# Decays of one state of each pair in PSUM, the edge weights in the bank of C's copies, and a new order inside a slot

### Which function is being tuned?

```python
proj = (x @ gat_w.T).reshape(n, NH, FOUT)
s_src = jnp.sum(proj * gat_a_src, -1)
s_tgt = jnp.sum(proj * gat_a_tgt, -1)
e = jax.nn.leaky_relu(s_src[src] + s_tgt[tgt], 0.2)
exp_e = jnp.exp(e - jnp.max(e))
...
agg = jax.ops.segment_sum(proj[src] * attn[:, :, None], tgt, num_segments=n)
...
dA = jnp.exp(dt[:, :, None] * A)
dBx = (dt * xc)[:, :, None] * Bm[:, None, :]
def step(h, t):
    dA_t, dBx_t, C_t = t
    h = dA_t * h + dBx_t
    return (h, h @ C_t)
_, y = lax.scan(step, jnp.zeros((xc.shape[1], D_STATE), xs.dtype), (dA, dBx, Cm))
```

### What does the change do?

Of the two decays of a pair, the first goes to a PSUM bank of its own (`pA`, one buffer), the second stays in SBUF. The scan of a pair becomes two scans of half the length. To free a bank, the edge weights share a bank with the copies of C; PE writes that bank only when DVE has read the old weights, and DVE and ACT touch the weights only when the copies of C are written or read, by new waits. The score arithmetic runs whole ahead of the scan or the readout, ACT's exponentials of it come last in a slot, and PE makes the copies of B a slot earlier, ahead of the chunk work, and behind the edge work.

```diff
@@ -524,7 +524,7 @@
...
-        "dt", "u", "B", "C", "dA", "dB", "h", "h0", "hc", "y", "skip", "gated", "o", "o_sb", "oT", "oT_sb", "stored")}
+        "dt", "u", "B", "C", "dA", "dB", "h", "first", "h0", "hc", "y", "skip", "gated", "o", "o_sb", "oT", "oT_sb", "stored")}
...
@@ -552,7 +552,7 @@
         pX = pTX[:, words:words + NJ * SPREAD].rearrange("p (j s) -> p j s", s=SPREAD)
         pS = [ps(f"fl_ps{b}", [P, 512])[:, 0:ROW] for b in range(2)]
         pW = ps("fl_pw", [P, 512])
-        weight = pW[:, 0:GU * NJ * NH].rearrange("p (c h) -> p c h", h=NH)
+        weight = pW[:, 2 * TC:2 * TC + GU * NJ * NH].rearrange("p (c h) -> p c h", h=NH)
         ACC = w["ACC"]
 
         def free(pool, p):
@@ -948,7 +948,8 @@
             H0, ZERO = sb("mb_h0", [P, N2, 2, KD]), sb("mb_zero", [P, 1])
             LOWER = sb("mb_lower", [P, 1])
             Y, O, OR = sb("mb_y", [P, KD, TC]), sb("mb_o", [P, KD, TC]), sb("mb_or", [RB, TS, D])
-            pB, pC = ps("fl_pb", [P, 2, TC]), ps("fl_pc", [P, 2, TC])
+            pB, pC = ps("fl_pb", [P, 2, TC]), pW[:, 0:2 * TC].rearrange("p (r t) -> p r t", r=2)
+            pA = ps("fl_pa", [P, 512])[:, 0:1 * KD * (1 + TC)].rearrange("p (s k t) -> p s k t", s=1, k=KD)
             pY, pM = ps("fl_py", [P, KD, TC]), ps("fl_pm", [P, 512])
             wide = lambda t: t[:, 0:KD * TC].rearrange("p (k t) -> p k t", k=KD)
             xs = dram["sorted_x"].rearrange("(c r p) d -> c p r d", p=RB, r=TS)
@@ -1099,6 +1100,7 @@
 
                 nc.vector.memset(LOWER[:], float(-np.log(ROOT)))
                 nc.vector.memset(dA[:, :, :, 0:1], 0.0).then_inc(s["set"], 1)
+                nc.vector.memset(pA[:, :, :, 0:1], 0.0).then_inc(s["set"], 1)
 
                 def inflow(p):
 
@@ -1120,8 +1122,10 @@
 
                         dve.wait_ge(s["h0"], 2 * m)
                         dve.wait_ge(s["hc"], m)
-                    line = lambda t: t.rearrange("p s k t -> p (s k t)")
-                    nc.vector.tensor_tensor_scan(line(H[:]), line(dA[:, n % 2 * 2:n % 2 * 2 + 2]), line(dB[:]), ZERO[:, 0:1],
+                    line = lambda t: t.rearrange("p k t -> p (k t)")
+                    nc.vector.tensor_tensor_scan(line(H[:, 0]), line(pA[:, 0]), line(dB[:, 0]), ZERO[:, 0:1],
+                                                 ALU.mult, ALU.add).then_inc(s["first"], 1)
+                    nc.vector.tensor_tensor_scan(line(H[:, 1]), line(dA[:, n % 2]), line(dB[:, 1]), ZERO[:, 0:1],
                                                  ALU.mult, ALU.add).then_inc(s["h"], 1)
 
                 def read_out(p):
@@ -1131,7 +1135,7 @@
                     if not early(m, 2):
 
                         dve.wait_ge(s["y"], m - 1)
-                    nc.vector.tensor_tensor(HC[:, n % 2], H[:, :, :, 1:], pC[:].unsqueeze(2).to_broadcast([P, 2, KD, TC]), ALU.mult
+                    nc.vector.tensor_tensor(HC[:, n % 2], H[:, :, :, 1:], pC.unsqueeze(2).to_broadcast([P, 2, KD, TC]), ALU.mult
                                             ).then_inc(s["hc"], 1)
 
                 def prepare(c, b, at):
@@ -1190,19 +1194,17 @@
                         give_out(c - 1, 1 - b)
                     if S:
                         add(dve, S - 3)
+                        if at % 2:
+                            dve.wait_ge(s["C"], two.number + 1)
                         scale(dve, S - 1)
                     steps = logits(dve, S) if S and S.n % GU == 0 else None
                     if steps:
-                        next(steps)
+                        for _ in steps:
+                            pass
                     if at % 2:
                         read_out(two)
                     else:
                         scan(two)
-                    if steps:
-                        next(steps)
-                        next(steps)
-                        next(steps)
-                        next(steps)
                     prepare(c + 1, 1 - b, at)
                     if at % 2:
                         inflow(two + 1)
@@ -1215,7 +1217,7 @@
                         prepare(0, 0, at)
                 inflow(two_states(Slot(0, 0)))
                 nc.vector.memset(dB[:, :, :, 0:1], 0.0).then_inc(s["set"], 1)
-                dve.wait_ge(s["set"], 13)
+                dve.wait_ge(s["set"], 14)
                 run(dve, slot)
                 add(dve, pair(PAIRS - 3))
                 scale(dve, pair(PAIRS - 1))
@@ -1230,7 +1232,7 @@
             def _(act):
                 act.wait_ge(s["weights"], 144)
                 nc.scalar.activation(AE[:], A[:], ACT.Exp).then_inc(s["rate"], 1)
-                act.wait_ge(s["set"], 12)
+                act.wait_ge(s["set"], 13)
 
                 def keep_last(p):
 
@@ -1244,11 +1246,18 @@
                 def decay(p):
 
                     m, n = p.number, p.n
-                    if not early(m, 4):
-
-                        act.wait_ge(s["h"], two_states(p).number - 1)
+                    if n % 2:
+                        to = dA[:, n // 2 % 2]
+                        if not early(m, 4):
+
+                            act.wait_ge(s["h"], two_states(p).number - 1)
+                    else:
+                        to = pA[:, 0]
+                        if not early(m, 2):
+
+                            act.wait_ge(s["first"], two_states(p).number)
                     for k in range(KD):
-                        ins = nc.scalar.activation(dA[:, n % 4, k, 1:], DT[:, n // NS % 2, k, :], ACT.Exp,
+                        ins = nc.scalar.activation(to[:, k, 1:], DT[:, n // NS % 2, k, :], ACT.Exp,
                                                    scale=A[:, k, n % NS:n % NS + 1])
                     ins.then_inc(s["dA"], 1)
 
@@ -1313,15 +1322,16 @@
                         one_hot(act, S + (GU + 1))
                     if at % 2:
                         keep_last(two_states(M))
-                    if S and S.n % GU == 0:
-                        weights(act, S)
                     if not early(c, 1):
                         give_out(c - 1, at)
                     prepare(c + 1, 1 - b, at)
-                    decay(M + 2)
+                    decay(M + 1 if at % 2 else M + 3)
                     if S:
                         keep_turned(act, S + GU)
                     if S and S.n % GU == 0:
+                        weights(act, S)
+
+                        act.wait_ge(s["hc"] if at % 2 else s["C"], two_states(M).number + 1)
                         weights_again(act, S)
 
                 for k in range(SCAT):
@@ -1441,17 +1451,26 @@
                     n, c = M.n, M.of(NS)
                     at, b = n % NS, n // NS % 2
                     two = two_states(M)
-                    if at % 2:
-                        copies_b(two + 1)
-                    else:
-                        copies_c(two)
                     if S:
                         edges_tensor(pe, S)
+                    last = S or pair_beside(M - 1)
+                    behind = not S and last.n % GU == 0
+                    if not at % 2:
+                        copies_b(two + 1)
+                        if not behind:
+
+                            pe.wait_ge(s["scaled"], last.number)
+                            copies_c(two)
                     if at % 2 and not early(M.number, 2):
                         sum_up(two - 1)
                     if not early(c, 1):
                         give_out(c - 1, at)
                     prepare(c + 1, 1 - b, at)
+                    if behind:
+
+                        pe.wait_ge(s["scaled"], last.number)
+                        pe.wait_ge(s["weight"], last.of(GU) + 1)
+                        copies_c(two)
 
                 for k in range(SCAT):
                     edges_tensor(pe, pair(G_RANK + k))
```

### What did one profiled run look like?

How to read it: one execution, slowest core, us unless ns; L and a number is a source line. 1 busy time by engine, 2 the same in 40 slices (tenths; PEclk the granted TensorE clock), 3 DMA queues, 4 the chain that set the end, 5 groups by cost and what they waited for, 6 DMA issues and landing times. The chain is left out here.

```text
span 3827.0 us, 60997 instructions
## 1 busy us (share of the span) xinstructions
PE 2903.3 (76%) x16306; PEld 2160.5 (56%) x16307; DVE 2658.3 (69%) x4225; ACT 2162.7 (57%) x4819; POOL 2649.4 (69%) x2119
## 2 busy tenths in 40 slices
PE   7465566517888788887888878878883888659998
PEld 5355445415565565665656655656652454448887
DVE  6577466626988988889888889889893788411111
ACT  2322377716777767677676777777772565412222
POOL 2788788877777777777777777777773477424443
PEclk9788777758999999899998999999996999879999
DMA  7333444455444444444444444444465243247675
GB/s 229 102 83 84 133 108 106 117 172 133 122 120 120 125 120 119 124 119 120 125 120 123 118 121 125 121 123 120 119 112 135 56 108 97 71 132 143 142 144 105
DMA packets 295783, 460.78 MB, mean 120 GB/s; under 512 B 59431, under 2 KB 217880, under 8 KB 295288
## 3 DMA queue, kind: packets, MB, share of 16 engines
q0 software_dynamic: 116320, 279.61, 30.5%
q1 hardware_dynamic: 179224, 178.73, 16.1%
HBM read 394.01 MB, written 63.43 MB: 120 GB/s over the span
## 5 line engine op out<-in xcount | busy, mean ns | idle before, releaser
L567 POOL DMA_INDIRECT el_g<-table,el_ix x1344 | 1548.0, 1152 | 410.8 <-issue 393.5
L683 PE MATMUL fl_ps<-el_g,el_oh 128*128 128x260 f32 x3520 | 964.2, 422 | 255.3 <-DVE el_g L610 206.6
L683 PEld LDWEIGHTS fl_ps<-el_g,el_oh 128*128 128x128 f32 x3520 | 702.1, 210 | 372.4 <-DVE el_g L610 215.5
L567 POOL DMA_INDIRECT el_g<-table,eg_src x436 | 592.8, 1360 | 155.9 <-issue 125.8
L610 DVE TENSOR_TENSOR el_g<-el_g,fl_pw 128x1024 f32<-128x1024 f32 x440 | 533.6, 1213 | 22.6 <-ACT fl_pw L654 22.6
L1124 DVE TENSOR_TENSOR_SCAN mb_h<-mb_dA,mb_zero,mb_dB 128x900 f32<-128x900 f32 x224 | 468.0, 2089 | 53.6 <-ACT mb_dA L1251 30.3
L1375 PE MATMUL fl_py<-mb_hc,ident 128*128 128x448 f32 x896 | 408.0, 579 | 0.5 <-DVE mb_hc L1134 0.5
L1251 ACT ACTIVATE mb_dA<-mb_dt,mb_a 128x224 f32<-128x224 f32 x900 | 382.8, 475 | 39.3 <-issue 20.0
L628 ACT ACTIVATE el_away<-el_dst,el_less 128x512 bf16<-128x512 bf16 x445 | 321.1, 722 | 107.9 <-DMA el_dst<-dst_rows 80.7
L2258 POOL DMA_INDIRECT out<-ex_y,ex_to x112 | 174.1, 1554 | 279.8 <-DVE ex_y L2217 255.0
L643 ACT CAST el_oh<-fl_ptx 128x512 f32<-128x512 bf16 x444 | 253.4, 571 | 199.3 <-PE fl_ptx L670 184.7
(11 more groups left out here) (306 smaller groups left out, 5383.2 us busy)
## 6 DMA issues: line engine op xcount, KB each, us to landing
el_dst<-dst_rows SPq DMA_DIRECT2D x446, 128.0 KB, 3.3
ex_w<-in_moe_W SPq DMA_DIRECT2D x56, 512.0 KB, 3.5
el_g<-table,el_ix POOLq DMA_INDIRECT x1344
ex_x<-routed_x SPq DMA_DIRECT2D x56, 257.0 KB, 2.7
el_g<-table,eg_src POOLq DMA_INDIRECT x436
mb_x<-sorted_x SPq DMA_DIRECT2D x30, 224.0 KB
table<-px_tr SPq DMA_DIRECT2D x7, 910.0 KB, 8.3
el_g<-in_x SPq DMA_DIRECT2D x7, 896.0 KB, 8.0
```

The costliest lines, as they stand in the source:

```text
L567: pool.indirect_dma_start(out=G[b // GU][:, b % GU * NJ + j, :], out_offset=None, in_=dram["table"], in_offset=bass.IndirectOffsetOnAxis(a ...
L683: mm = nc.tensor.matmul(pS[n % 2], OH[:, n % (2 * GU), j, :], G[n // GU % 2][:, n % GU * NJ + j, :], start=j == 0, stop=j == NJ - 1)
```

### How fast was the old version?

| | before |
|---|---|
| median of 3 runs | 3825.22 us (3823.93 to 3827.93) |
| profiled execution | 3828.74 us, span 3827.0 us |
| mean granted clock | 0.896 |
| PE busy | 2903.3 us (76%) |
| DVE busy | 2658.3 us (69%) |
| POOL busy | 2649.4 us (69%) |
| ACT busy | 2162.7 us (57%) |

### Did it help?

Run time went up by 1.3%.

The kernel became slower: 3874.54 us, median of 6 runs (3871.09 to 3875.82), beside 3825.13 us for the kernel before in the same session. The ratio is 1.0127, with a 95% interval from 1.0114 to 1.014. The profiled execution has a span of 3868.7 us at a mean granted clock of 0.882.

The account below looks back on a forecast made before the run. POOL and DVE were taken to bound the loop together, and DVE after the change: 126 us of work plus 8 us idle, 134 us per iteration instead of 140. 14 x 6 = 84 us saved gives 3741 us, range 3685 to 3815.

Parts of the forecast that it names:

- I take 8 us of idle left: DVE in the loop: 8 us of idle left per iteration beside 126 us of work, so 134 us per iteration.
- The coupling through the bank: Shared PSUM bank: C's copies wait for the scaling and the next scaling for them, so some idle comes back.
- POOL and DVE bound the loop together: Loop before: POOL, pausing only 0.30 us between gathers, and DVE, 124 us of work in 140, set the pace together.
- Step on GpSimd's relief: POOL's gathers: only the second half scan holds them, about 0.5 us on average, so POOL falls to about 127.5 us.
- Step on the fixed cost of the second scan: DVE's scan cut in two: one more fixed cost per pair, estimated at 0.14 us, giving 126 us of work.
- Step on the waits for B's copies and for the decays: DVE's waits per iteration, 4.3 us for B's copies and 2.8 us for decays, should both mostly go.
- The rival: PE reaches C's copies late, having to meet DVE's scaling; DVE stands before each scaling; 3.5 us per iteration added, 3875 us; chance of slower 0.17.

### Why was the prediction wrong?

**The outcome and its cause.** The kernel went from 3825.1 to 3874.5 us, where 3741 us had been forecast. The main cause is TensorE's wait for VectorE's scaling ahead of C's copies in the third slot of each chunk, which the shared PSUM bank forced, with the projection of the next chunk placed behind it. With that projection moved ahead of the wait, and nothing else changed, the kernel took 3819.9 us: all of the 49 us and 5 us more came back. That explains the loss against the kernel before, and not the whole miss: without the stall the kernel was still 79 us above the forecast.

**How the stall turned into time.** In the chunk looked at, TensorE stood 2.88 us there. Its granted clock was 0.58 in the next 6.2 us. The projection took 3.22 us and the sums behind it 2.83 us; with the projection moved ahead of the wait they took 1.70 and 1.93 us. A part of this was there before the change, where the clock was 0.69 in the same place and they took 2.30 and 2.94 us. How much of the loss is the stand itself and how much the lower clock was not separated. The chunk's convolution started 2.60 us after the scan of its slot, where it started 0.77 us after it before the change. The edge sums stand behind the convolution, VectorE adds them, and GpSimd may refill their buffers only after them. VectorE waited 4.72 us there. Its waits for these sums rose from 24.0 to 98.9 us over 1400 us of the loop. With the projection moved they were 60.3 us, which is 3.9 us less for an iteration, and 14 iterations of 3.9 us are the 54.6 us that came back. The other 36 us of the rise are there without the stall.

**Step "I take 8 us of idle left": failed.** This is the step that broke the forecast. VectorE's work was put at 126 us for an iteration and is 125.8 us; its idle time was put at 8 us and is 17.6 us, with an iteration of 143.35 us instead of 134. No row gave the 8 us. Two things made it too small. The first is the stall: with the projection moved ahead of the wait the idle time is 13.7 us, in an iteration of 139.5 us. The coupling through the bank had been named, but what stands behind the wait in TensorE's in-order list had not been asked. The second, 5.7 us of the 9.6, is there without the stall: idle time that was to vanish moved to another place. VectorE no longer waits for B's copies (35.6 us over 1400 us of the loop before), but even with the projection moved it waits 36 us more for the sums. That comes with the new order, as with the order alone, one scan and a bank of their own for C's copies, the waits for the sums are 63.3 us too. Which part of the order brings them stays open. With C's copies in their own bank and none of those waits (one scan for a pair, all decays in SBUF) the kernel took 3808.0 us, and with the shared bank and its waits 3867.5 us: 59.5 us, some 4.3 us for each of the 14 iterations.

**Step "POOL and DVE bound the loop together": half wrong.** That GpSimd hardly paused between gathers was read as a bound. (Its longest pause between 1500 and 2900 us was 0.8 us, and not 0.30.) With the scan cut in two in the kernel before, both halves in SBUF, the mean gather fell from 1153 to 1063 ns and GpSimd began to wait, 163.5 us for sums, while the kernel slowed to 3857.6 us. An iteration had 1.9 us more of VectorE's work and became 1.8 us longer, with 16.2 us of idle time as before. This fits a loop in which VectorE's work and its waits set the pace, and an engine without pauses is merely slowed to it; that GpSimd's holds by the scans adapt to the pace was not shown by itself.

**Step on GpSimd's relief, only the second half scan holding it, and 127.5 us for an iteration instead of 140: right, and worth nothing here.** A gather beside the PSUM scan took 0.95 us, one that began in the second scan 1.63 us. The mean gather fell to 1031 ns; less the free 945 ns, times 96, that leaves 8.3 us of holding for an iteration, where 8 had been forecast (127.5 less 119.5). With the projection moved ahead of the wait, a return to one scan for a pair and SBUF decays, which gives the whole hold back, made the kernel faster, 3807.6 against 3819.9 us.

**Step on the fixed cost of the second scan, 0.14 us on VectorE for a pair: right in kind, too small.** It was 1.150 + 1.130 - 2.089 = 0.19 us for a pair, 43 us over 224 pairs. Cut alone in the kernel before, it cost 31 us; in the kernel after, where VectorE waits for TensorE anyway, taking the split and PSUM away returned only 7 us, which the intervals do not separate from nothing. Once the stall was gone it returned 12 us.

**Step on the waits for B's copies and for the decays, which were to mostly go: half right.** B's copies no longer held VectorE, but their wait had been oversized: 35.6 us lie in 9.8 iterations of that stretch and not in eight, so 3.6 us for each and not 4.3 (and over eight it would have been 4.5). And the waiting for the sums grew by as much, as said above. The wait for decays only fell from 22.6 to 18.7 us. The new order by itself is a gain: with one scan for a pair and separate banks it took 19 us off the kernel before.

**The rival.** The case named on the other side, that TensorE reaches C's copies late because it must meet the scaling, with 3.5 us an iteration and 3875 us, is in the main what happened. One part of it was not seen: VectorE did not stand before each scaling (3.0 us over 1400 us of the loop), but before adding the sums. That its size fits to the microsecond is in part luck. The waits through the bank cost 59.5 us and not 49; the new order, which saves 19 us, and the split with PSUM, 7 us here, bring the sum to about 48 us. A chance of 0.17 was too low for a new wait of one in-order engine on another in the same slot, when TensorE had 20 us to spare in 140 and VectorE 16.

### What carries over to other kernels?

When two uses share a PSUM bank, count what stands behind the new wait in the in-order list, and not only the wait's own length: here work that needed nothing from the other engine stood behind it, and with that work ahead of the wait 54.6 us came back. When a change takes away one wait, ask for which one the engine will stand next: here the 35.6 us gained at B's copies came back as waits for the sums. An engine that never pauses is not thereby the bound; see whether making it faster turns into waits for others. Before cutting an instruction in two to free a neighbour, price the second fixed cost on the engine that may be the pacer.

### What did the runs show of the hardware?

- TensorE's granted clock fell around such a wait. In 3.1 us with 0.27 us of work it was 0.75, and in the 6.2 us of work that followed 0.58. The matmuls of that projection took 510 ns on average over the loop, beside 353 ns with the wait filled and 427 ns in the kernel before.
- A scan that reads its decays from PSUM does not hold GpSimd's indirect gathers (0.94 or 0.95 us for all 163 that started in its first 1.1 us), and one that reads both inputs from SBUF does (1.63 us in a half scan, 2.17 us in a whole one). A held gather ends some 0.75 us after the scan, so how long it is held depends on when it starts. The scan that reads PSUM is no quicker itself: 1150 ns from PSUM beside 1160 ns from SBUF for 450 elements. The Trainium skill, page "SBUF — State Buffer", section "Who interferes with whom", says that a DVE instruction with at most one SBUF input, outside certain fast modes, does not contend with GpSimd, while one with two SBUF inputs contends with a GpSimd instruction that reads SBUF. The traces agree in both cases (0.95 us beside the scan that reads PSUM, 1.63 and 2.17 us beside those that read SBUF alone).
- Cutting a scan of 900 elements (2089 ns) in two costs 0.19 us with one half reading PSUM, and 0.20 us with both in SBUF (1160 + 1129 ns). Even with both halves in SBUF the mean gather fell from 1153 to 1063 ns.
